# A fused cross-attention and expert-attention block: the output phase as one row of 128 steps, with four of eight experts as float32 products

**Trace summary.** How to read it: one execution, slowest core, us unless ns; L and a number is a source line. 1 busy time by engine, 2 the same in 40 slices (tenths; PEclk the granted TensorE clock), 3 DMA queues, 4 the chain that set the end, 5 groups by cost and what they waited for, 6 DMA issues and landing times.

```text
span 455.2 us, 9398 instructions
## 1 busy us (share of the span) xinstructions
PE 402.5 (88%) x3624; PEld 279.4 (61%) x3624; DVE 346.8 (76%) x654; ACT 215.6 (47%) x550; POOL 323.2 (71%) x383
## 2 busy tenths in 40 slices
PE   0883799999999999999998998499989799999965
PEld 0673368778787787886876676265545454554533
DVE  2534879888998898889989976759997784784743
ACT  1276345648466566474565435335534244253321
POOL 4134467878688788787888989559979495796721
PEclk9999979999999999999999999789999999999989
DMA  8900000000000000000020046100000000000000
GB/s 297 370 2 1 1 1 1 1 1 1 2 2 1 1 1 2 3 1 1 3 93 1 1 135 183 55 1 3 0 1 0 1 3 0 6 7 2 1 12 23
DMA packets 5308, 13.94 MB, mean 31 GB/s; under 512 B 784, under 2 KB 1936, under 8 KB 5264
## 3 DMA queue, kind: packets, MB, share of 16 engines
q1 hardware_dynamic: 5264, 13.35, 8.6%
HBM read 12.83 MB, written 0.52 MB: 29 GB/s over the span
## 4 chain that ended last, share of the span: by engine, by line
PE 64%; POOL 13%; DVE 10%; issue 7%; ACT 5%; DMA 1%; DVEq 0%; SPq 0%; POOLq 0%; ACTq 0%
PE ps L759 13%; PE ps L567 6%; PE ps L568 5%; PE ps L569 5%; POOL g_lo L1629 5%; PE ps L550 5%; PE ps L485 4%; PE ps L638 3%; POOL gy L1563 3%; PE ps L599 3%; PE ps L519 3%; PE ps L575 3%; PE ps L751 2%; PE ps L831 2%; PE ps L507 2%
## 5 line engine op out<-in xcount | busy, mean ns | idle before, releaser
L1260 DVE TENSOR_TENSOR gy<-ps,gate 128x512 f32<-128x512 f32 x128 | 84.8, 684 | 15.1 <-PE ps L569 7.9
L1563 POOL TENSOR_TENSOR gy<-gy 128x512 f32<-128x512 f32 x64 | 84.6, 1322 | 11.2 <-DVE gy L1260 11.2
L1629 POOL TENSOR_TENSOR g_lo<-gy,g_hi 128x512 fp32r<-128x512 f32 x52 | 69.0, 1349 | 22.8 <-ACT g_hi L1097 21.9
L1488 DVE TENSOR_TENSOR gy<-ps,oT_all 128x512 f32<-128x512 f32 x88 | 56.4, 681 | 22.0 <-PE ps L751 21.6
L567 PE MATMUL ps<-wv_hi,srcT_hi 128*128 128x512 f32 x128 | 59.5, 465 | 4.3 <-DVE gy L1260 3.3
L1097 ACT ACTIVATE g_hi<-gy 128x512 fp32r<-128x512 f32 x52 | 32.4, 630 | 51.3 <-DVE gy L1488 44.5
L1565 POOL TENSOR_TENSOR gy<-gy 128x256 f32<-128x256 f32 x64 | 49.1, 767 | 5.0
L568 PE MATMUL ps<-wv_lo,srcT_hi 128*128 128x512 f32 x128 | 51.5, 402 | 0.0
L569 PE MATMUL ps<-wv_hi,srcT_lo 128*128 128x512 f32 x128 | 51.4, 402 | 0.0
L759 PE MATMUL ps<-g_lo,wo_hi 64*128 64x512 f32 x160 | 49.7, 621 | 0.0
L1629 POOL TENSOR_TENSOR g_lo<-x_att,g_hi 128x512 fp32r<-128x512 f32 x28 | 36.2, 1301 | 12.4 <-ACT g_hi L1097 12.1
(11 more groups left out here) (205 smaller groups left out, 854.7 us busy)
## 6 DMA issues: line engine op xcount, KB each, us to landing
oT_all<-in_Wv SPq DMA_DIRECT2D x8, 512.0 KB, 11.1
big_w<-in_Wo SPq DMA_DIRECT2D x8, 512.0 KB, 3.7
x_all<-in_x SPq DMA_DIRECT2D x1, 512.0 KB, 3.5
c_all<-in_ctx SPq DMA_DIRECT2D x1, 512.0 KB, 4.5
gy<-in_mask SPq DMA_DIRECT2D x1, 512.0 KB, 5.9
Wq_sb<-in_Wq SPq DMA_DIRECT2D x1, 512.0 KB, 6.9
Wk_sb<-in_Wk SPq DMA_DIRECT2D x1, 512.0 KB, 7.7
late_w<-in_const_sel SPq DMA_DIRECT2D x1, 512.0 KB, 3.5
```

What stands on the lines that cost most here:

```text
L1260: dve.tensor_tensor(gy[:, h % 4], Y[h % 2].rearrange("p (e n) -> p e n", e=E), gate[:, i % 2, 0, h, :].unsqueeze(2).broadcast_to([P, E, HD ...
L1488: dve.tensor_tensor(g_ring[s % RING], BC[s % 4], oT_all[:, 2 * quad + pair, hf * HTOK:(hf + 1) * HTOK], ALU.mult).then_inc(p_gm.sem, 1)
L1563: pool.tensor_tensor(g[:, :, 0:4, :], g[:, :, 0:4, :], g[:, :, 4:8, :], ALU.add).then_inc(f_es.sem, 1)
L1629: pool.tensor_tensor(g_lo[:, q % 4, :], g_ring[s % RING], g_hi[:, q % 4, :].bitcast(F32), ALU.subtract).then_inc(p_lo.sem, 1)
```

**Old kernel.**

- median of three runs: 457.46 us (456.28 to 457.69)
- the profiled execution's own time: 456.96 us
- its span: 455.2 us
- mean granted TensorE clock: 0.975
- TensorE busy: 402.5 us (88%)
- VectorE busy: 346.8 us (76%)
- GpSimd busy: 323.2 us (71%)
- ScalarE busy: 215.6 us (47%)

**Reference program.**

```python
x = x + cross_attention(layernorm(x), ctx, mask)        # 16 heads of 8
src = layernorm(x)                                      # 1024 tokens x 128, float32
def moe_attn(x):                                        # 16 heads of 64, 8 experts, top 2
    q, k = rope(x @ Wq), rope(x @ Wk)
    v = einsum('bsd,bhse,hedp->bhsp', x, gate(x, Wsel_v), Wv)
    o = softmax(q @ k.T / 8) @ v
    go = gate(x, Wsel_o)
    return einsum('bhsp,bhse,hepd->bsd', o, go, Wo)     # the output phase
r = layernorm(src + moe_attn(src)) * ln1_g + ln1_b
z = r + relu(r @ W1 + b1) @ W2 + b2                     # the tail
x = x + layernorm(z) * ln2_g + ln2_b
```

**Change tried.** The two halves become one row of 128 steps on TensorE. It is entered from within the last tile: the first gates are spread right after its last transposes, and its sums, reciprocals, values and gate transposes move to later steps of the row. The last tile's expert sums of pairs 2 and 7 go to VectorE as one reduction each. The residual comes straight from `src_all` and no longer through a copy in `z2_t`. Four experts of eight are direct. The pieces of `wo_low` are cut in two, three of them stand in the last tile, and the places of the tail work move. The ring of products and the PSUM banks are renumbered to fit.

```diff
+        f_esd = sem("f_esd")
+        SUM_ON_DVE = (2, 7)
+        ON_POOL = [pair for pair in range(HP) if pair not in SUM_ON_DVE]
...
-        DIRECT = 3
-        ORDER = ((0, 3, 4, 1, 5, 6, 2, 7), (3, 0, 4, 5, 1, 6, 7, 2))
+        DIRECT = 4
+        ORDER = ((0, 4, 1, 5, 2, 6, 3, 7), (4, 0, 5, 1, 6, 2, 7, 3))
...
-        TAIL_SHIFT = 31
+        TAIL_SHIFT = 27
         AHEAD = 4
+        MID = (DIRECT + E + 1) // 2
+        PE_AT = (3, 4, 8, 27, 34)
+        DVE_AT = (3, 14, 18, 22)
+        ACT_AT = (6, 16, 20, 30)
+        ROUND_AT = (9, 16, 26, 34)
+        LOW_AT = (5, 8, 10, 12, 24, 26, 28, 31, 36, 38, 42, 44)
+        BIAS_AT = (50, 52)
...
-        g_ring = [gy[:, k, :, :].rearrange("p e n -> p (e n)") for k in range(4)]
-        g_ring += [x_att[:, 8 * k:8 * k + 8, :].rearrange("p h s -> p (h s)") for k in range(RING - 4)]
+        g_ring = [x_att[:, 8 * k:8 * k + 8, :].rearrange("p h s -> p (h s)") for k in range(RING - 4)]
+        g_ring += [gy[:, k, :, :].rearrange("p e n -> p (e n)") for k in range(4)]
         wo_now = big_w[:, :, :].rearrange("p (a b) n -> p a (b n)", b=2).rearrange("p a (e n) -> p a e n", e=E)
         LAST_SPLIT = max(s for s in range(STEPS) if not direct(s))
-        acc = [(ps[:, 0, :], ps[:, 5, :]), (ps[:, 3, :], ps[:, 4, :])]
-        BC = [ps[:, 1, :], ps[:, 6, :], ps[:, 7, :], ps[:, 2, :]]
+        acc = [(ps[:, 6, :], ps[:, 7, :]), (ps[:, 3, :], ps[:, 4, :])]
+        BC = [ps[:, 2, :], ps[:, 0, :], ps[:, 1, :], ps[:, 5, :]]
...
+            def residual(hf):
+
+                if hf == 0:
+                    pe.wait_ge(xs_x2.sem, xs_x2.at(TILES - 1))
+                for t in range(HT):
+                    pe.matmul(acc[hf][0][:, P * t:P * t + P], src_all[:, HT * hf + t, :], ident, start=(t == 0),
+                              stop=False, skip_group_check=True)
...
                 if x is not None:
                     x_otrans(x)
                 f_value(i, 15)
+                if i == TILES - 1:
+                    residual(0)
...
             def spread_two(hf, s):
+                if hf == 1 and s < 4:
+                    pe.wait_ge(p_gm.sem, p_gm.at(0, STEPS + s - 2))
                 if s >= 4:
                     pe.wait_ge(p_gm.sem, p_gm.at(hf, s - 2))
                 for k in (s, s + 1):
+                    if hf == 0 and k in (1, 2):
+                        pe.wait_ge(f_vg.sem, f_vg.at(TILES - 1, H - 2 + k))
+                    if hf == 0 and k == 3:
+                        pe.wait_ge(f_att.sem, f_att.at(TILES - 1))
...
-            def experts(hf, beside):
-
-                pe.wait_ge(p_res.sem, p_res.at(hf))
-                for t in range(HT):
-                    pe.matmul(acc[hf][0][:, P * t:P * t + P], z2_t[:, t, :], ident, start=(t == 0), stop=False,
-                              skip_group_check=True)
-                for s in range(0, AHEAD, 2):
-                    spread_two(hf, s)
-                for s in range(STEPS + LATE):
-                    if s % 2 == 0 and s + AHEAD < STEPS:
-                        spread_two(hf, s + AHEAD)
-                    if s < STEPS:
-                        if hf == 0 and s % (2 * E) == 0:
-                            pe.wait_ge(wo_split.sem, 2 * (s // (2 * E)) + 2)
-                        main(hf, s)
-                    if s >= LATE and not direct(s - LATE):
-                        low(hf, s - LATE)
-                    if s < STEPS:
-                        beside(s)
+            def experts(beside):
+
+                for t in range(2 * STEPS + LATE):
+                    ahead, s, late = t + AHEAD, t % STEPS, t - LATE
+                    if t % 2 == 0 and ahead < 2 * STEPS:
+                        if ahead == STEPS:
+                            pe.wait_ge(f_otev.sem, f_otev.at(last))
+                            pe.wait_ge(f_got.sem, f_got.at(last))
+                        spread_two(ahead // STEPS, ahead % STEPS)
+                    if t < 2 * STEPS:
+                        if t < 2 * E and s in (0, 1, 4):
+                            pe.wait_ge(wo_split.sem, {0: 2, 1: 3, 4: 4}[s])
+                        elif t < STEPS and s % (2 * E) == 0:
+                            pe.wait_ge(wo_split.sem, 4 * (s // (2 * E)) + 4)
+                        main(t // STEPS, s)
+                    if late >= 0 and not direct(late % STEPS):
+                        low(late // STEPS, late % STEPS)
+                    if t < 2 * STEPS:
+                        beside(t // STEPS, s)
...
-                if s == 0:
+                if s == PE_AT[0]:
                     d_values(last, 0)
-                if s == 1:
+                if s == PE_AT[1]:
                     d_values(last, 1)
-                if s == 12:
+                if s == PE_AT[2]:
+                    d_sums(last)
+                if s == PE_AT[3]:
                     d_gtrans(last)
-
+                if s == PE_AT[4]:
+                    pe.wait_ge(f_got.sem, f_got.at(last))
+                    residual(1)
...
             last = TILES - 1
             pe.wait_ge(f_got.sem, f_got.at(last - 1))
             pe.wait_ge(loads["sel"].sem, 16)
-            d_sums(last)
-            pe.wait_ge(f_att.sem, f_att.at(last))
-            pe.wait_ge(f_rcs.sem, f_rcs.at(last))
-            experts(0, first_half)
+            spread_two(0, 0)
+            spread_two(0, 2)
+            experts(lambda hf, s: second_half(s) if hf else first_half(s))
...
+                if i == TILES - 1 and h % 2 == 1 and h // 2 in SUM_ON_DVE:
+                    dve.wait_ge(f_vg.sem, f_vg.at(i, h + 1))
+                    dve.tensor_reduce(v[:, h - 1:h + 1, 0:HD],
+                                      gy[:, h % 4 - 1:h % 4 + 1, :, :].rearrange("p k e n -> p k n e"), AX_X,
+                                      ALU.add).then_inc(f_esd.sem, 1)
...
+            def wo_low(k, part):
+
+                own = slice(DIRECT, MID) if part == 0 else slice(MID, E)
+                dve.wait_ge(wo_rounded.sem, k + 1)
+                dve.tensor_tensor(wo_part[1][:, k, own, :], wo_now[:, k, own, :],
+                                  wo_part[0][:, k, own, :].bitcast(F32), ALU.subtract).then_inc(wo_split.sem, 1)
...
+                if s == 1:
+                    wo_low(1, 1)
+                if s == DVE_AT[0]:
+                    d_sum(TILES - 1)
+                if s == DVE_AT[1]:
+                    d_reciprocal(TILES - 1)
+                if s == DVE_AT[1] + 1:
+                    d_gates(TILES - 1)
+                if s == DVE_AT[2]:
                     d_go_rest(TILES - 1)
-                if s == 9:
+                if s == DVE_AT[3]:
                     d_go_low(TILES - 1)
-                if s in (2, 11, 17, 22, 29, 37):
-                    wo_low(2 + (2, 11, 17, 22, 29, 37).index(s))
+                if s in LOW_AT:
+                    n = LOW_AT.index(s)
+                    wo_low(2 + n // 2, n % 2)
+                if s in BIAS_AT:
+                    tail_bias(BIAS_AT.index(s))
+
+            def second_half(s):
+
+                if s == 5:
+                    tail_take(0)
+                if s == 7:
+                    tail_take(1)
+                early_tails(s, ((0, 11), (1, 14), (2, 28), (3, 31), (4, 32), (5, 34), (6, 36)), tail)
...
-                    if s < RING and hf == 1:
-                        dve.wait_ge(p_main.sem, p_main.at(0))
-                        dve.wait_ge(p_lo.sem, p_lo.at(0))
+                    if hf == 0 and s in (2, 4):
+                        dve.wait_ge(f_es.sem, f_es.at(TILES - 1, 3 * sum(p <= s // 2 + 5 for p in ON_POOL)))
+                    if s < RING and hf == 1 and direct(STEPS + s - RING):
+                        dve.wait_ge(p_main.sem, p_main.at(0, STEPS + s - RING + 1))
+                    if s < RING and hf == 1 and not direct(STEPS + s - RING):
+                        dve.wait_ge(p_lo.sem, p_lo.at(0, splits(STEPS + s - RING)))
...
-            d_sum(TILES - 1)
-            for k in range(2):
-                wo_low(k)
-            dve.wait_ge(fs_src.sem, fs_src.at(TILES - 1))
-            dve.wait_ge(xs_keep.sem, xs_keep.at(TILES - 1))
-            dve.tensor_copy(z2_t, src_all[:, 0:HT, :]).then_inc(p_res.sem, 1)
-            d_divide(TILES - 1)
-            dve.wait_ge(f_es.sem, f_es.at(TILES - 1))
             experts(0, first_half)
-            dve.tensor_copy(z2_t, src_all[:, HT:2 * HT, :]).then_inc(p_res.sem, 1)
-            tail_take(0)
-            tail_take(1)
-            tail_bias()
...
+                if i == TILES - 1 and pair in SUM_ON_DVE:
+                    return
+                n = ON_POOL.index(pair) if i == TILES - 1 else pair
```

More of the change, by code:

```diff
@@ L302, in sum_bank, with last_sum_bank @@
             return ps[:, 2 + a, 0:HP]
+        def last_sum_bank(a):
+            return ps[:, 3 + a, 0:HP]
         def oT_banks(i):
@@ L350, in build @@
         VEC_LOADS, FF_LOADS = 2, 2
-        p_res, p_bc, p_gm, p_main = sem("p_res"), sem("p_bc", STEPS), sem("p_gm", STEPS), sem("p_main", STEPS)
```

(119 more changed lines are left out.)

4 lines of the change are left out of this document (2 added, 2 removed).

**Effect.** The kernel now needs 2.3% less time.

The changed kernel takes 446.51 us (median of four runs, 445.30 to 447.52) against 457.38 us (four runs, 456.28 to 457.69). The ratio is 0.9766, with a 95% interval of 0.9734 to 0.9797: 2.3% faster. The forecast was 444 us in a range of 438 to 452.

What follows compares the result with a forecast made beforehand. TensorE was taken to bound the output phase, but not all of it. Halves of 61.5 and 73 us made 134.5 against 148.9, 14 us off; earlier entry might give 1 more, stalls return 2: about 444 us, range 438 to 452.

Steps and rivals of the forecast that it cites:

- TensorE would pace the whole row: Output phase: sixteen steps with eight direct ones cost TensorE 14.25 us, so each half has 57 us of steps.
- The second half was put at 73 us: Second half of the output phase: 57 us of steps plus 16 us of tail work, against 71.6 us before.
- VectorE's load in the first half: VectorE's busy time there rises from 51.1 to 57 us or so, with half pieces, sums and biases.
- the first half would take 61.5 us: From the last gated product: 57 us of steps plus about 4.5 for the last tile's values, sums, transposes and residual.
- 2 us of stalls: First half: VectorE's higher load brings some stalls back, 2 us.
- handing two expert sums to VectorE: Entry: VectorE takes two sums whose first GpSimd addition is 1.32 us; an earlier entry may give 1 us more.
- the fourth direct expert pays: Output phase: 2.7 us more TensorE work over 128 steps; GpSimd loses 16 of 80 subtractions, no longer pacing the first half.
- The gap between the halves, 4.3 us: Between the two halves: 4.3 us contained in the old 148.9 us from 284.6 to 433.5 us.
- The strongest other side, 460 us: First steps: late pieces and expert sums on VectorE stall every step; only 2.7 us extra TensorE work remains; slower given 0.05.

**Why the prediction was right.**

The main cause, as it was measured: in the kernel before TensorE stood idle for VectorE for 12.1 us of the output phase, 6.0 us at its entry, 2.6 between its halves and 3.5 inside them; in the changed kernel 1.3 us for VectorE and 0.6 for ScalarE are left, all at the entry. For the entry and the gap between the halves, experiments show two parts: the order of the stages (an entry ahead of the last tile's sums, no cut), and VectorE's other work, taken away from in front of the first products. With the entry late again and the row cut between the halves the kernel loses 6.4 us (451.71 us); with TensorE's row whole, but VectorE's weight pieces, residual copies and bias back ahead of the first products, it loses 4.5 us (449.48 us). No run tried both together, and they share a small piece of VectorE's work, so that they add up is not shown; if they do, they make 10.9 of the 12.6 us between the kernel before given four direct experts (its two halves kept) and the changed kernel. The rest stays open: the expert sums handed to VectorE, the halved weight pieces inside the halves and the places of the tail were not tried apart.

**The forecast of 444 us for a measured 446.5.** The direction, the place and the size held; two steps did not, and one term was too small.

**That TensorE would pace the whole row.** This held, behind the entry. The price per step was taken from the pace of undisturbed steps, 14.25 us for sixteen, and 14.2 was measured; TensorE was busy for all of the 61.2 us after the entry and 72.45 of the next 72.5. The second half was put at 73 us and took 72.5, and VectorE's load in the first half was put at about 57 us of 61.5 and was 56.05 of 61.2.

**That the first half would take 61.5 us from the last gated product on, with 2 us of stalls besides.** It took 65.1 us, from 284.6 to 349.7 us. This is the mis-sized term, by 1.6 us: the sum let products start at once, but TensorE's first one starts at 288.5 us, 3.9 us in. VectorE, in order, first has the last gated products (to 285.09 us), then the reduction of the last pair (1.93 us), then the first product of the row, and TensorE waits 1.25 us for it. The 2 us of stalls were forecast spread over the half; they lie at the entry, and behind it there are none.

**That handing two expert sums to VectorE would bring the entry forward by another microsecond.** This step failed. The last gated product ended at 285.28 us before and at 285.09 after. Before, VectorE had waited 0.99 and 1.30 us for GpSimd's sums ahead of its last gates, and these waits did go (0.46 and 0.43 us are left, for TensorE's value products); but GpSimd's three additions, 1.32, 0.77 and 0.48 us, became a reduction of 2.00 us on VectorE in the tile for the one pair and of 1.93 us behind the last gates for the other, so what left GpSimd arrived in VectorE's queue. The three weight pieces that moved into the tile (0.41, 0.81 and 0.70 us) are not what kept the gates back: with them out of it again the last gated product still ended at 285.22 us. The sums themselves were not tried alone. The Trainium skill, in "VectorE: DVE Perf Modes", under the rules for kernel authors, calls `tensor_reduce` the slowest operation of VectorE and advises to consider restructuring one on a hot path. The trace agrees in part: this one of 1.93 us stood between the last gate and the first product, where the two gates ahead of it took 1.29 us together for as many elements, but a reduction over adjacent elements took 1.21 us.

**That the fourth direct expert pays, since GpSimd no longer paces the first half.** This step failed too. GpSimd had been busy for 53.4 of 65.5 us, and lay on the chain that ended last from 302 to 330 us, but little was lost by it. Forty steps of three direct experts need 34.8 us of TensorE at 0.87 each and took 37.0 in the kernel before; with four direct they need 35.6 at 0.89 and took 35.9 there. So about 2 us of waiting were there to be had, against 2.7 us of extra TensorE work over all 128 steps. And 1.70 us of it was one wait of TensorE behind one weight piece, for which VectorE took 3.91 us while GpSimd was at its subtractions; pieces of the same size took 0.81 to 0.82 us four times. In the row there was less still: with three direct experts those forty steps, with a residual and the gate transposes in them, took 36.5 us, and with four 37.0, though GpSimd was busy in 19.82 of 20 us with three. With the experts changed alone the kernel took 457.79 us against 456.71 (by the ratio 0.4% slower, with an interval of 0.1 to 0.7%), and the changed kernel with three direct experts again took 443.42 us, 2.4 us less than with four by the ratios to the kernel before. So the net losses were 1.9 and 2.4 us, in keeping with the forecast price of 2.7 us of TensorE work; what failed is the return.

**The gap between the halves, 4.3 us.** It went: VectorE's lead over the kernel before grew by 3.9 us there. But the cut alone, put back, cost 1.6 us by the ratios, whose intervals overlap, and TensorE waited 1.3 us where it had waited 2.6: the old gap also held VectorE's bias of 1.22 us, ahead of the first product.

**The strongest other side, 460 us.** VectorE would hold up each step. Only its condition at the entry came about: 1.3 us, once. The 2.5 us by which the forecast was too low are made up, all but 0.4, of three small errors: the first half took 1.6 us more than its sum with the stalls, the earlier entry, worth 1 us, did not come, and the second half took 0.5 us less.

**What to carry to other kernels.**

When a pipeline of engines is cut by a stage boundary, look at the engine that has to start the next stage, not only at the one that stands idle: with a few microseconds of VectorE's work put back just before the first products, 4.5 us of this gain of 10.7 were lost. A helper engine that is 80% or even 99% busy, and stands on the chain of what ended last, need not be worth relieving: here, with GpSimd busy for 19.82 of 20 us, TensorE did not wait at all. Count the waits of the bottleneck engine for it, and set them against what the relief costs that engine. And a change made of two parts should be timed part by part; here one of the two cost 2 us where it was meant to pay.

**What the runs showed of the hardware.**

The cost of an idle stretch of TensorE goes on after it. The granted clock from 290 to 300 us was 1.00 in the changed kernel, where TensorE waited 0.6 and 1.3 us at the entry; 0.77 with the late entry, 0.83 with VectorE's work put back, 0.88 with four direct experts in the old halves, and 0.52 in the kernel before, where TensorE was busy for 2.55 of the 7.5 us ahead:

```profile
290.00:300.00 10.00, 8.90 (x72) 5.52 (x74) 4.71 (x8) 1.23 (x2) 3.12 (x3) 0.52 0.00 0
```

This is the level of 1.2 GHz in place of 2.4 for nearly all of that stretch. The two kernels of old halves have almost the same waits ahead of it (4.9 and 4.7 us) and differ in the clock granted after them, so, by one traced execution of each, the price of one idle stretch is not a fixed one: the first 16 steps took 18.0 us at 0.52 and 15.2 at 0.88, though with a direct expert more, and 15.7 in the changed kernel at 1.00, where the last tile's sums stand among them too. With the late entry step 0 came 2.2 us later but step 16 3.2 us later; with VectorE's work back, 1.8 and 3.4. The Trainium skill, in "TensorE: Matmul & The Clock Gate", Part 1, says that the clock has two states, half and full, and that the half one is where it falls when TensorE is idle; the rows agree.

A reduction over eight experts that lie 64 elements apart took 1.93 to 2.00 us for 128x1024 elements on VectorE, and the row sums over as many adjacent elements 1.21 us.

One and the same subtraction on VectorE, a weight piece of 128x640 elements, took 0.81 to 0.82 us four times in the kernel before, 1.50 to 1.88 us three times and 3.91 us once. The last ran from 329.63 to 333.54 us, while GpSimd's subtractions ran without a gap until 332.86 us:

```profile
329.06 1.30 POOL L1629 TENSOR_TENSOR g_lo<-x_att,g_hi 128x512 fp32r<-128x512 f32 x1
330.31 2.55 POOL L1629 TENSOR_TENSOR g_lo<-gy,g_hi 128x512 fp32r<-128x512 f32 x2
```

That GpSimd's work made it long fits the times, but no run tried it apart.
